# Attention's step in four ticks, one for each bank of four heads

**Profiler page.** The page is one execution under the profiler, slowest core; times in us unless marked ns, Lnnn a source line. Parts: engine busy times, 40 slices in busy tenths (PEclk is TensorE's granted clock), DMA queues, the critical chain, the costliest instruction groups (busy, mean ns, idle before and its releaser), DMA issues.

```text
span 1175.2 us, 31229 instructions
## 1 busy us (share of the span) xinstructions
PE 950.1 (81%) x10109; PEld 834.2 (71%) x10110; DVE 667.1 (57%) x1475; ACT 637.3 (54%) x1505; POOL 317.4 (27%) x440
## 2 busy tenths in 40 slices
PE   3676667777776666640999999999999998999997
PEld 2566666666565555520898998999899897888886
DVE  4788888888888888843333323323323332455455
ACT  2766666666666666620655555554554553544542
POOL 5234444444444444330000000000000002445443
PEclk9778787777788888855999999999999999999999
DMA  4333222233223222115211111111111112333333
GB/s 137 106 111 98 95 92 84 97 98 98 94 93 98 86 95 96 46 54 184 65 56 45 45 54 46 43 54 53 36 54 54 43 37 89 103 106 124 118 107 100
DMA packets 84089, 96.71 MB, mean 82 GB/s; under 512 B 9416, under 2 KB 77648, under 8 KB 84048
## 3 DMA queue, kind: packets, MB, share of 16 engines
q1 hardware_dynamic: 73296, 75.01, 20.1%
q0 software_dynamic: 6144, 16.79, 4.4%
q10 hardware_dynamic: 4608, 4.37, 1.2%
HBM read 60.74 MB, written 35.39 MB: 82 GB/s over the span
## 4 chain that ended last, share of the span: by engine, by line
PE 43%; DMA 4%; DVE 3%; issue 1%; SPq 1%; ACT 1%; ACTq 1%; POOL 0%; DVEq 0%; POOLq 0%
PE ps L82 14%; PE ps L84 14%; PE ps L83 14%; DMA xg<-xnt_dram 2%; PE ps L1119 1%; DMA out<-og 1%; DMA b_sb<-in_b 1%; DVE og L1083 1%; SPq L882 0%; DVE cg L1080 0%; DVE cg L1075 0%; ACTq L924 0%; SPq L867 0%; ACT a L966 0%; ACT a_h L972 0%
## 5 line engine op out<-in xcount | busy, mean ns | idle before, releaser
L943 ACT ACTIVATE a<-ps,b_sb 128x256 f32<-128x256 f32 x312 | 130.5, 472 | 159.1 <-PE ps L84 156.6
L402 ACT ACTIVATE p<-ps,mx 128x128 f32<-128x128 f32 x512 | 142.9, 390 | 120.0 <-DVE mx L483 120.0
L82 PE MATMUL ps<-xbt_h,w_h 128*128 128x256 f16 x624 | 171.0, 274 | 3.4 <-DVE xbt_l L1035 3.4
L83 PE MATMUL ps<-xbt_l,w_h 128*128 128x256 f16 x624 | 170.9, 274 | 0.0
L84 PE MATMUL ps<-xbt_h,w_l 128*128 128x256 f16 x624 | 170.8, 274 | 0.0
L82 PE MATMUL ps<-w_h,a_h 128*128 x624 | 170.1, 273 | 0.1
L83 PE MATMUL ps<-w_l,a_h 128*128 x624 | 170.1, 273 | 0.0
L84 PE MATMUL ps<-w_h,a_l 128*128 x624 | 170.1, 273 | 0.0
L908 POOL COPY ig<-pos_all 128x1 uint32 (+1 forms) x64 | 8.7, 178 | 515.3 <-DMA ydisp<-og 451.5
L1035 DVE TENSOR_TENSOR xbt_l<-ps,xbt_h 128x512 f16<-128x512 f32 x39 | 27.0, 692 | 207.9 <-ACT xbt_h L948 207.9
L1039 DVE TENSOR_TENSOR a_l<-a,a_h 128x2048 f16<-128x2048 f32 x39 | 89.4, 2293 | 83.8 <-ACT a_h L952 83.8
(11 more groups left out here) (193 smaller groups left out, 2894.4 us busy)
## 6 DMA issues: line engine op xcount, KB each, us to landing
stage<-in_w SPq DMA_DIRECT2D x32, 512.0 KB, 3.5
xb<-xdisp SPq DMA_DIRECT2D x39, 256.0 KB, 2.6
ydisp<-og SPq DMA_DIRECT2D x39, 256.0 KB, 2.2
xs<-in_x SPq DMA_DIRECT2D x32, 128.0 KB, 2.1
cs<-in_ctx SPq DMA_DIRECT2D x32, 128.0 KB, 2.1
xr<-in_x SPq DMA_DIRECT2D x32, 128.0 KB, 2.1
x_dram<-x SPq DMA_DIRECT2D x32, 128.0 KB, 3.4
xnt_dram<-xnt SPq DMA_DIRECT2D x32, 128.0 KB, 1.7
```

What stands on the lines that cost most here:

```text
L82: eng.matmul(out, stationary[0], moving[0], start=start, stop=False)
L83: eng.matmul(out, stationary[0], moving[1], start=False, stop=False)
L402: ins = act.activation(p[par][:, n, :], ps[:, g, i * P:(i + 1) * P], ACT.Exp, bias=mx[par][:, n:n + 1])
L943: ins = act.activation(a32[:, f * R:(f + 1) * R], h_ps(f), ACT.Silu, scale=1 / WSCALE, bias=b1_sb[:, bass.ds(own_e * FB + f, 1)])
```

**Starting point.**

| what | before |
|---|---|
| time, median of 3 (lowest to highest) | 1175.79 us (1175.7 to 1177.37) |
| the profiled execution: its time / its span | 1177.05 / 1175.2 us |
| TensorE, VectorE, ScalarE, GpSimd busy, share of the span | 81%, 57%, 54%, 27% |
| granted TensorE clock, mean of the core | 0.894 |
| attention, to VectorE's last routing instruction | about 526 us |
| granted TensorE clock, 300 to 333 us (attention) / 620 to 1175 us (experts) | 0.81 / 0.99 |

**Task.**

```python
# x, ctx: (32, 128, 256) f32; 16 heads of 16
def _L0_xattn_ref(query, key, value, ...):
    q, k, v = proj(query, w_q, b_q), proj(key, w_k, b_k), proj(value, w_v, b_v)
    scores = jnp.einsum('bhqd,bhkd->bhqk', q, k) / jnp.sqrt(jnp.float32(D_K))
    attn = jax.nn.softmax(scores, axis=-1)
    out = jnp.einsum('bhqk,bhkd->bhqd', attn, v)
    out = out.transpose(0, 2, 1, 3).reshape(B, -1, HEAD_NUM * D_K)
    return out @ w_o.T + b_o
x = x + jnp.tanh(g_xattn[0]) * _L0_xattn_ref(_layernorm(x), ctx, ctx, ...)
x = x + jnp.tanh(g_ffn[0]) * _L0_ffn_ref(_layernorm(x), ...)   # logits, softmax, top 2, experts, shared
```

**Change tried.** The step is divided into four ticks. In the tick of bank g, ScalarE takes the exponentials of bank g and copies the transposes of bank g-1; VectorE splits the transposes of bank g-2 and takes the maxima of bank g+1; TensorE transposes bank g-1, multiplies bank g-2 with the values and makes the scores of bank g+2. Everything else (projections, layernorms, output, routing) is dealt out among the ticks, some of it one step earlier or later than before, and the loop has one step more. The exponentials `p` have one buffer instead of two, and the small PSUM tiles lie in other banks. The scores' loop over the groups, innermost before, is gone: one call makes one bank's.

```diff
-        p = two("p", [P, NH, P])
+        p = buf("p", [P, NH, P])
...
-        FIRST, LO, HI, LAST = -2, 6, 30, NB + 2
+        FIRST, LO, HI, LAST = -2, 6, 28, NB + 3
...
 # TensorE: the scores
-                        wait(pe, pt_ready, GRP * (b - 1) + pair[-1] + 1)
-                        for d in range(KB):
-                            for i, j in ((0, 0), (0, 1), (1, 0)):
-                                for g in pair:
-                                    r = slice(32 * g, 32 * g + 32)
-                                    ins = pe.matmul(ps[:, g, D * d:D * d + D], q[par][i][r, d, :],
-                                                    km[par][j][r, d, :, :].rearrange("p i k -> p (i k)"),
-                                                    start=(i == j), stop=(i == 1))
...
+            def score(b, g, par):
+                if g == 0:
+                    pe.wait_ge(qk_ready, b + 1)
+                wait(pe, pt_ready, GRP * (b - 1) + g + 1)
+                r = slice(32 * g, 32 * g + 32)
+                for d in range(KB):
+                    for i, j in ((0, 0), (0, 1), (1, 0)):
+                        ins = pe.matmul(ps[:, g, D * d:D * d + D], q[par][i][r, d, :],
+                                        km[par][j][r, d, :, :].rearrange("p i k -> p (i k)"),
+                                        start=(i == j), stop=(i == 1))
+                ins.then_inc(s_mm, 1)
...
 # TensorE: the third of the four ticks
+                if live(t, NB):
+                    turn(t, 1)
+                    attend(t, 0, par)
+                if live(t + 1, NB):
+                    score(t + 1, 0, o)
...
+                        ins = pe.transpose(turn_ps[:, KB + k, :], cs[par][:, k * P:(k + 1) * P], ident[:])
+                    ins.then_inc(acts_mm, 1)
+                b = t - 2
...
+                        three(pe, o_ps, parts(ot, k), parts(wa, WO, k), k == 0, False)
+                    pe.matmul(o_ps, ones[:], bias[:, WO, :], start=False, stop=True).then_inc(oproj_mm, 1)
...
 # ScalarE: the second tick
+                if live(t, NB):
+                    expo(t, par, 1)
+                    turned(t, 0)
...
 # VectorE: the third tick
                 if live(t, NB):
-                    maxima(t, par, 2)
+                    turned(t, 0)
+                    maxima(t, par, 3)
```

More of the change, by code:

```diff
@@ L184, in attention @@
         mx = two("mx", [P, NH])
-        p = two("p", [P, NH, P])
-        bias32, bias_l = (p[i][0:2, 0:4 * D // P, :].rearrange("r h k -> r (h k)") for i in range(2))
+        p = buf("p", [P, NH, P])
+        bias32, bias_l = (p[0:2, i * 4 * D // P:(i + 1) * 4 * D // P, :].rearrange("r h k -> r (h k)") for i in range(2))
         bias_h = v["w1_hl"][0][0:2, 0:8 * D].bitcast(F16)
@@ L203, in attention @@
         pos = two("pos", [P, TOPK], U32)
[L208 to L216, removed]
+        av_ps = ps[:, 4, 0:NH * VW].rearrange("p (h w) -> p h w", h=NH)
+        rank_ps = logit_ps = ps[:, 5, 0:E]
+        xnt_ps = ps[:, 5, 0:D].rearrange("p (n k) -> p n k", n=KB)
+        ot_ps = ps[:, 6, 0:D].rearrange("p (n k) -> p n k", n=KB)
+        v_ps, o_ps = ps[:, 6, 0:D], ps[:, 5, 0:D]
+        turn_ps = qk_ps = ps[:, 7, :].rearrange("p (n k) -> p n k", n=4)
         def four(g):
@@ L265, in step @@
                 if live(b, NB):
-                    wait(sp, xn_ready, b - 1)
+                    sp.wait_ge(attn_w_ready, 1)
+                    wait(sp, w_split[par], half(b, par))
+                    sp.dma_start(chunk_sb(stage[par][:], par), chunk_dram(b, par)).then_inc(w_staged[par], 16)
+                b = t - 3
+                if live(b, NB):
+                    wait(sp, xnt_ready, b + 1)
+                    sp.dma_start(v["xnt_dram"][bass.ds(b * P, P), :],
+                                 xnt[1 - par][:].rearrange("p i n k -> p (i n k)")).then_inc(xnt_stored[1 - par], 16)
+                b = t + 4
+                if live(b, NB):
                     wait(sp, acts_mm, b - 1)
@@ L275, in step @@
                                      zeros[:]).then_inc(v["dummy_zeroed"], 16)
-                b = t - 1
+                b = t
                 if live(b, NB):
                     wait(sp, x2_ready, b - 1)
[L279 to L284, removed]
+                    sp.dma_start(xr[par][:], v["x_rows"][bass.ds(b * P, P), :]).then_inc(res_loaded[par], 16)
                 b = t - 2
@@ L288, in step @@
                     sp.dma_start(v["x2_dram"][bass.ds(b * P, P), :], x2[par][:]).then_inc(x2_stored[par], 16)
[L289 to L292, removed]
+            steps(sp, FIRST - 2, LO, HI, LAST, step)
             for i in range(2):
@@ L347, in step @@
             def step(t, par):
+                b = t + 2
+                if live(b, NB):
+                    wait(pool, acts_mm, b - 1)
+                    wait_apart(pool, spare, ln1_stats, b + 1)
+                    rstd(b, par, mv1, var1, rs1, pool1_self)
+                    pool.tensor_scalar(xn[par][:], xs[par][:], mv1[par][:, 0:1], rs1[par][:],
+                                       ALU.subtract, ALU.mult).then_inc(xn_ready, 1)
+                b = t - 4
+                if live(b, NB):
+                    pool.wait_ge(xn2_ready, b + 1)
+                    wait_apart(pool, spare, pos_ready, b + 1)
+                    for k in range(TOPK):
+                        pool.indirect_dma_start(
+                            out=v["xdisp"], out_offset=bass.IndirectOffsetOnAxis(pos[par][:, k:k + 1], 0),
+                            in_=xn2[par][:], in_offset=None).then_inc(scattered[par], 16)
                 b = t - 2
@@ L420, in step @@
[L420 to L432, removed]
+                o = 1 - par
@@ L437, in step @@
                 if live(t, NB):
-                    expo(t, par, 0)
-                b = t - 2
+                    expo(t, par, 1)
+                    turned(t, 0)
+                b = t - 3
                 if live(b, NB):
                     act.wait_ge(xnt_mm, b + 1)
-                    wait(act, xnt_stored[par], 16 * half(b, par))
+                    wait(act, xnt_stored[o], 16 * half(b, o))
                     wait(act, lr_mm, b - 1)
-                    act.activation(xnt[par][:, 0], xnt_ps, ACT.Copy).then_inc(xnt_hi, 1)
@@ L445, in step @@
[L445 to L453, removed]
+                    act.activation(xnt[o][:, 0], xnt_ps, ACT.Copy).then_inc(xnt_hi, 1)
@@ new lines, in step @@
+                b = t + 1
+                if live(b, NB):
+                    act.wait_ge(qk_mm, b + 1)
+                    wait(act, s_mm, GRP * (b - 1))
+                    act.activation(q[o][0][:], qk_ps[:, 0:KB, :], ACT.Copy, scale=QSCALE)
+                    for i in range(2):
+                        ins = act.activation(km[o][0][:, :, i, :], qk_ps[:, KB:2 * KB, :], ACT.Copy,
+                                             scale=headmask[:, i:i + 1])
+                    ins.then_inc(q_hi, 1)
@@ new lines, in step @@
+                if live(t, NB):
+                    expo(t, par, 2)
+                    turned(t, 1)
+                b = t + 1
+                if live(b, NB):
+                    act.wait_ge(v_mm, b + 1)
+                    wait(act, av_mm, GRP * (b - 1))
+                    act.activation(vals[o][0][:, :, 0:DH], v_ps.rearrange("p (h w) -> p h w", h=NH),
+                                   ACT.Copy).then_inc(v_hi, 1)
+                b = t - 3
+                if live(b, NB):
+                    act.wait_ge(logit_max, b + 1)
+                    wait(act, route_ready, b)
+                    act.activation(pexp[:], lr[:], ACT.Exp, bias=lmax[:],
+                                   accum_out=v["sum_all"][:, bass.ds(b, 1)]).then_inc(rexp_ready, 1)
@@ L454, in _ @@
+                if live(t, NB):
+                    expo(t, par, 3)
+                    turned(t, 2)
+                b = t + 2
+                if live(b, NB):
+                    act.wait_ge(acts_mm, b + 1)
+                    wait(act, v_mm, b - 1)
+                    act.activation(acts[par][0][:], turn_ps, ACT.Copy).then_inc(acts_hi, 1)
             steps(act, FIRST, LO, HI, LAST, step)
@@ L489, in step @@
             def step(t, par):
+                op = 1 - par
+                r, o, n = t - 3, t - 4, t + 2
+                routes, places, norms = live(r, NB), live(o, NB), live(n, NB)
                 if isinstance(t, int) and t == FIRST + 1:
                     weights_low()
+                if isinstance(t, int) and t == 0:
+                    dve.wait_ge(gate_ready, 1)
+                if live(t - 1, NB):
+                    turned(t - 1, 2)
+                if norms:
+                    dve.wait_ge(in_loaded[par], 32 * half(n, par) + 32)
+                    wait(dve, xn_ready, n - 1)
+                    dve.bn_stats(st1[par][:], xs[par][:]).then_inc(ln1_self, 1)
@@ new lines, in step @@
+                if live(t, NB):
+                    maxima(t, par, 1)
+                if norms:
```

(157 more changed lines are left out.)

177 lines of the change are left out of this document (39 added, 138 removed).

**Outcome.** Slower: a run takes 10.2% more time than it did.

The kernel after takes 1297.4 us (1287.3 to 1303.7, 4 runs), the kernel before 1175.9 us. The ratio is 1.102, 95% interval 1.095 to 1.110: slower by 122 us.

A forecast was written before the change was run, and what follows sets the result against it. VectorE's own order was taken as the bound, at about 13.9 us a step: 31 x 1.2 = 37 us gained, 2 or so lost at the end, 1175.8 - 35 = 1141 us, range 1117 to 1168.

The forecast's parts named there:

- TensorE would need at most 12.8 us a step: Attention step: TensorE takes 12.8 us with the added score time at mean clock 0.81, less if its hole goes.
- the 3.7 us hole: Attention step: TensorE stands 3.72 us until xn2, before its clock falls to half; the forecast counted on this going.
- The rival named in the prediction: Attention: TensorE stops and starts every tick, clock low, bound at 15.6 us a step: 1193 us; chance of slower 0.12.
- VectorE's own order would be the bound: Attention step: VectorE's order limits the four ticks; 12.7 us with waits becomes about 13.9 us a step.
- A bank's round: Attention: one bank's passes, exponentials, transposes, copy, products and scores sum to some 5 us, so not the bound.
- VectorE would wait 0.8 us for the output projection in the third tick: Attention, third tick: the projection stands behind transposes, products and scores, so VectorE waits an estimated 0.8 us.
- Bank by bank the scores would no longer overlap: Attention scores on TensorE: 24 matmuls take 2.6 us instead of 0.66, 2 us more a step at full clock.
- One more step at the end would cost 2 us or so: End of the attention loop: one added step, mostly latency that was there before, costs 2 us or so.
- the experts would stay: Experts' stage, more than half of the time: no change.
- The sum: Whole kernel: 31 steps x 1.2 = 37 us gained, 2 or so lost at the end; 1175.8 - 35 = 1141 us.

**Why the prediction was wrong.**

The main cause of the 122 us is that TensorE runs at half clock for most of attention, and the second is that the ticks hand work from engine to engine in one chain. With 22 idle matmuls (the filler) added to each step, and nothing else, the granted clock between 60 and 500 us went from 0.63 to 0.93 and the time from 1297.4 to 1220.4 us. With three handovers moved as well it went to 1191.8 us, where 1175.9 was the time before. The two are not two fixed sums: with the three handovers moved first, the time fell by 56 us and the clock rose to 0.74, and the filler then took off 49 more. So the clock is worth 77 us taken first and 49 taken last.

- **TensorE would need at most 12.8 us a step, less if the clock rose, since the 3.7 us hole ahead of each fall to half would be gone; the prediction counted on that.** This is the step that failed. The hole went, but shorter ones took its place, of 1.3 to 2 us in several ticks or of 1.0 to 1.3 us once a step, and the clock stayed at half for 0.74 of the time where it had been 0.38. It did not fall more often (20 times from 60 to 500 us, against 29), it came back later, and for 177 us not at all. TensorE's busy time rose to 16.8 us a step, not to 12.8. The sum had a slip too: it added 2 us of scores at the full clock to 10.8 us at a clock of 0.81, where 2 us become an estimated 2.5 (2 / 0.81). The rival named in the prediction, that TensorE stops and starts in every tick, keeps a low clock and becomes the bound, is what happened, most plainly in those 177 us, of which TensorE was busy for 166. Its price was too small: 15.6 us a step and 1193 us in all, against a measured 18.6 and 1297. It took today's mean clock of 0.81 as the level that would stay, and got 0.63.
- **VectorE's own order would be the bound.** It was not. VectorE's idle time rose from 2.3 to 6.9 us a step. A bank's round was summed as some 5 us against 13.6 of four ticks, and that sum said nothing about the other chain, which runs through everything a step does. VectorE's routing releases the rank products (two matmuls that count the rows each expert has so far) at the head of TensorE's step; behind them, and behind the projection of q and k, stand the transposes of bank 0; ScalarE's copy of those stands ahead of its q and k; then VectorE's split of q and k, then TensorE's products, then the output projection, then VectorE's x2 (the block's input plus its attention output). This chain is read from the order of the code. With three of its links moved, all together, the time fell by 56 us alone, and by 28.6 us on top of the filler; which of the three counts most stays open.
- **VectorE would wait 0.8 us for the output projection in the third tick.** The mechanism was right, the size was not: 63.2 us in 23 times, 2.7 us each. At a clock of 0.93 it was still 2.3 us. Only with the output projection moved ahead of the scores and transposes was it 0.8 (18.9 us in 25 times). So the estimate was three times too low even where the clock is left out; the projection stands behind one bank's products and scores and four transposes of 128 rows, and TensorE starts on these only when VectorE has released the products.
- **Bank by bank the scores would no longer overlap, 2 us more a step at the full clock.** The overlap is gone as said: 0.11 us for each matmul where it had been 0.11 us for four. But the cost is not a number of its own. In the kernel before, scores made bank by bank took 0.7 us more a step, as the banks still overlapped in part, and cost nothing (1176.4 us), since the hole behind them took it up. In the kernel after, two of three products left out gave back 66 us, with the clock rising from 0.63 to 0.79 at once, so work and clock are not parted in that figure.
- **One more step at the end would cost 2 us or so, and the experts would stay.** The last `on` to the end took 5.4 us more, and the start another 8.5 us that the prediction did not have. The experts did stay.
- **The sum** took 1.2 us off each step by removing waits from VectorE, and had no term for waits that the new order makes. The measured change is 3.5 us a step the other way.

**What to carry to other kernels.**

Before work is spread evenly over a step, look at what TensorE does between its bursts: here one to three holes of one or two microseconds a step went with a clock of 0.63, and one of nearly four with 0.81, and what runs at the low level is paid at half speed. Read the granted clock of the window together with the busy share, because 0.87 busy at clock 0.63 and 0.89 busy at 0.93 look alike on the page and differ by 77 us. And when a step is cut into ticks, follow one chain through all engines for a whole step, side work included; a bank's own round, which had time to spare here, isn't the one that binds.

**What the runs showed of the hardware that was not expected.**

The clock stayed at half through long stretches in which TensorE hardly stopped. In the kernel after, from 308 to 321 us, TensorE does not stop at all by the trace, and the granted clock is 0.50 (length, then busy us of TensorE, its weight loads, VectorE, ScalarE and GpSimd, the granted clock, DMA share, GB/s):

```profile
308.00:321.00 13.00, 13.00 (x103) 10.24 (x101) 8.64 (x28) 6.88 (x20) 4.60 (x7) 0.50 0.19 59
```

From 158 to 335 us TensorE is busy 166 of 177 us, and the granted clock is 0.50 all along; it came back only in the window of 335 to 336 us. The holes there are short, one of 1.30 us at 306 us and one of 1.05 us at 327 us, one in each step. In the kernel after with two of the three products of the scores left out, the clock rose in both steps from 300 to 337 us, each time just behind the projection of q and k. Whether the filler raised the clock by closing holes or by the kind of work that it is was not tried, and stays open: the runs show only that it raised it, at a busy share that hardly changed.

The Trainium skill, page "TensorE: Matmul & The Clock Gate", section "A second HAM failure mode: psum-queue depth-cycling", tells of a kernel in which frequent short idle times between groups of matmuls made the clock go back and forth. The trace here agrees in that (1.00 at 340 to 342 us, 0.50 at 350 to 352, 1.00 again at 356 to 358). From 158 to 335 us it shows no such going back and forth, and the clock stayed at half.
